# DLRM tower on one core: ten looked-up features, one buffer of gathered rows, subtractions between the one-hot halves

## The diff under test

Ten features are looked up on TensorE and 16 are gathered. Both halves share one row buffer, and the gather of a group of four waits until the transposes of that group of the half before are done; the dense rows likewise. The subtraction reads the upper part of the table directly, without a copy of it in PSUM, and stands between the first two and the last two one-hot columns of a pair. The last chunk's pairs land in the upper part of the first table.

```diff
-SMALL = 9
+SMALL = 10
...
-        rows = [sb(f"rows{n}", [P, (G + 1) * D]) for n in range(Q)]
+        rows = sb("rows", [P, (G + 1) * D])
...
-        last_pairs = rows[0][0:KR + 1, 0:KT * CHUNK].rearrange("r (t n) -> r t n", t=KT)
+        last_pairs = table_hi[0:KR + 1, 0, 0:KT * CHUNK].bitcast(fp32).rearrange("r (t n) -> r t n", t=KT)
...
-        two_psG = pb("psG", [P, 2, 512])
-        two_psM = pb("psM", [P, 2, 2, CHUNK])
-        psG = [two_psG[:, i, :] for i in range(2)]
-        psM = [two_psM[:, i, :, :] for i in range(2)]
-
-        upper_parts = [two_psG[:, :, :].rearrange("p i n -> p (i n)"),
-                       two_psM[:, :, :, :].rearrange("p i k n -> p (i k n)")]
+        psG = [pb(f"psG{i}", [P, 512]) for i in range(2)]
+        psM = [pb(f"psM{i}", [P, 2, CHUNK]) for i in range(2)]
...
-                    if not (isinstance(m, int) and m == 0):
-
-                        pool.wait_ge(t_full, t_fill(m - 1, q, t) + 1)
+                    if not (isinstance(m, int) and m == 0 and q == 0):
+
+                        pool.wait_ge(t_full, t_fill(m, q, t) - NT + 1)
...
                 sp.wait_ge(t_full, t_fill(m, q, NT - 1) + 1)
-                load_dense(m + 1, q)
+                load_dense(*((m, q + 1) if q + 1 < Q else (m + 1, 0)))
...
             def last_step(m, u):
+                sp.wait_ge(t_full, t_fill(m, 0, NT - 1) + 1)
+                load_dense(m, 1)
                 store_half(m - 1, 1 - u, 1, range(S))
...
                 copy(table_hi[:, i, :], staged[i % STAGES][0:KP, :]).then_inc(hi_ready, 1)
-                act.wait_ge(hi_ready, i + 1)
-                if i >= 2:
-
-                    act.wait_ge(lo_ready, i - 1)
-                copy(upper_parts[i % 2][0:KP, :], table_hi[:, i, :].bitcast(fp32)).then_inc(upper_ready, 1)
...
-                dve.wait_ge(upper_ready, i + 1)
-                dve.tensor_tensor(table_lo[:, i, :], staged[i % STAGES][0:KP, :], upper_parts[i % 2][0:KP, :],
+                dve.wait_ge(hi_ready, i + 1)
+                dve.tensor_tensor(table_lo[:, i, :], staged[i % STAGES][0:KP, :], table_hi[:, i, :].bitcast(fp32),
                                   ALU.subtract).then_inc(lo_ready, 1)
...
+            for i in range(2):
+                clear = dve.memset(psG[i][:, :], 0.0)
+            clear.then_inc(products_clear, 1)
             dve.wait_ge(constants_ready, 2)
             for pair in range(NPAIRS):
-                onehots(0, pair, range(0, RING))
+
+                onehots(0, pair, range(0, CS // 2))
                 for i in range(2 * pair, min(2 * pair + 2, SMALL)):
                     split(i)
-                onehots(0, pair, range(RING, CS))
+                onehots(0, pair, range(CS // 2, CS))
...
             def last_step(m, u):
-                dve.wait_ge(t_full, t_fill(m, 0, NT - 1) + 1)
+
+                dve.wait_ge(small_full, small_fill(m, NPAIRS - 1) + 1)
                 dve.memset(last_pairs[:, 0, :], 1.0).then_inc(last_ones_ready, 1)
...
-                            pe.wait_ge(lo_ready, SMALL)
+                            pe.wait_ge(products_clear, 1)
```

More of the change, by code:

```diff
@@ L178, in dlrm_tower @@
         hi_ready = sem("hi_ready")
-        upper_ready = sem("upper_ready")
+        products_clear = sem("products_clear")
         lo_ready = sem("lo_ready")
@@ L275, in gather @@
                             pool.indirect_dma_start(
-                                out=rows[q][:, v * D:(v + 1) * D], out_offset=None, in_=tables[GATHERED[v]],
+                                out=rows[:, v * D:(v + 1) * D], out_offset=None, in_=tables[GATHERED[v]],
                                 in_offset=bass.IndirectOffsetOnAxis(ap=index[:, n, GATHERED[v]:GATHERED[v] + 1], axis=0),
@@ L300, in load_dense @@
                 at = m * CHUNK + q * P
-                sp.dma_start(rows[q][:, G * D:], dense[bass.ds(at, P), :]).then_inc(dense_ready[q], 16)
+                sp.dma_start(rows[:, G * D:], dense[bass.ds(at, P), :]).then_inc(dense_ready[q], 16)
             def load_wanted(m, pair):
@@ L425, in _ @@
                 if pair == 2:
-                    load_dense(0, 1)
                     for q in range(Q):
@@ L671, in transposes @@
                 for v in vs:
-                    last = pe.transpose(psT[bank][:, v % 4 * P:(v % 4 + 1) * P], rows[q][:, v * D:(v + 1) * D], ident[:, :])
+                    last = pe.transpose(psT[bank][:, v % 4 * P:(v % 4 + 1) * P], rows[:, v * D:(v + 1) * D], ident[:, :])
                 last.then_inc(t_full, 1)
```

## The computation

```python
e = jnp.stack([tbl_0[ids[:, 0]], ..., tbl_25[ids[:, 25]]], axis=1)      # 2048 x 26 x 128
sd = jnp.einsum('bfd,bd->bf', e, dense)
ss = jnp.einsum('bfd,bgd->bfg', e, e)
z = jnp.concatenate([dense, sd, ss[:, iu, ju]], axis=1)                 # iu, ju: upper triangle
h = jnp.concatenate([z, dense], axis=1)
h = jnp.maximum(h @ W_top1 + b_top1, 0.0)
h = jnp.maximum(h @ W_top2 + b_top2, 0.0)
y = h @ W_top3
```

## The kernel as it stood

| | before |
|---|---|
| time, median of 3 | 385.4 us |
| profiled execution: time, span | 389.39 us, 387.6 us |
| TensorE busy | 339.3 us (88%) |
| VectorE busy | 194.2 us (50%) |
| ScalarE busy | 193.7 us (50%) |
| GpSimd busy | 259.6 us (67%) |
| mean granted TensorE clock | 0.96 |

### One profiled run, no edit

The page is one execution under the profiler, slowest core; times in us unless marked ns, Lnnn a source line. Parts: engine busy times, 40 slices in busy tenths (PEclk is TensorE's granted clock), DMA queues, the critical chain, the costliest instruction groups (busy, mean ns, idle before and its releaser), DMA issues.

```text
span 387.6 us, 14163 instructions
## 1 busy us (share of the span) xinstructions
PE 339.3 (88%) x6056; PEld 306.1 (79%) x6056; DVE 194.2 (50%) x589; ACT 193.7 (50%) x235; POOL 259.6 (67%) x280
## 2 busy tenths in 40 slices
PE   0456689799899998999899999999999999898767
PEld 0456678799788887989788998889888999787656
DVE  1678689559811785248713873196416852002000
ACT  1687425476614664366615664456355554534211
POOL 6777777777777777777777777777777777730000
PEclk9988699899989999999999999999999999999888
DMA  5999857445672258525542456245533552242120
GB/s 136 241 229 244 175 127 170 98 101 140 127 130 69 75 134 137 112 69 143 137 119 71 114 146 138 71 102 145 137 76 80 130 125 64 65 87 50 29 39 2
DMA packets 58562, 44.43 MB, mean 115 GB/s; under 512 B 37123, under 2 KB 52419, under 8 KB 58504
## 3 DMA queue, kind: packets, MB, share of 16 engines
q1 hardware_dynamic: 48172, 25.46, 31.3%
q0 software_dynamic: 8704, 17.84, 17.4%
q10 hardware_dynamic: 1628, 0.26, 0.4%
HBM read 37.78 MB, written 5.76 MB: 112 GB/s over the span
## 4 chain that ended last, share of the span: by engine, by line
PE 61%; DMA 17%; SPq 9%; issue 5%; ACT 4%; DVE 2%; ACTq 1%; POOL 1%
PE psL L649 26%; PE psM L730 10%; PE psG L700 8%; DMA pairs<-products 7%; DMA products<-gram 7%; PE psM L737 6%; PE psT L672 5%; SPq L226 4%; SPq L241 4%; PE psM L726 4%; DMA rows<-in_tbl,index 2%; ACT vec L452 2%; PE psM L742 1%; ACT gram L452 1%; DVE onehot L598 1%
## 5 line engine op out<-in xcount | busy, mean ns | idle before, releaser
L275 POOL DMA_INDIRECT rows<-in_tbl,index x272 | 258.5, 950 | 83.6 <-issue 79.5
L598 DVE TENSOR_SCALAR onehot<-wanted,row_of 125x256 fp32r<-125x256 int32 x576 | 180.8, 384 | 136.8 <-PE psL L649 128.0
L649 PE MATMUL psL<-onehot,table_hi 125*128 125x256 f32 x576 | 154.2, 303 | 12.7 <-issue 7.1
L649 PE MATMUL psL<-onehot,table_lo 125*128 125x256 f32 x576 | 146.5, 290 | 0.0
L649 PEld LDWEIGHTS psL<-onehot,table_hi 125*128 125x128 f32 x576 | 114.6, 199 | 15.6 <-issue 7.4
L649 PEld LDWEIGHTS psL<-onehot,table_lo 125*128 125x128 f32 x576 | 114.6, 199 | 0.4 <-issue 0.4
L452 ACT ACTIVATE vec<-psT 128x512 f32<-128x512 f32 (+1 forms) x78 | 87.7, 1124 | 41.2 <-PE psT L672 41.1
L452 ACT ACTIVATE vec<-psL 128x512 f32<-128x512 f32 (+1 forms) x40 | 44.4, 1109 | 46.9 <-PE psL L649 45.2
L700 PEld LDWEIGHTS psG<-vec 128*27 128x27 f32 x4096 | 46.0, 104 | 23.3 <-issue 18.2
L700 PE MATMUL psG<-vec 128*27 128x26 f32 x4096 | 55.1, 192 | 7.4 <-issue 5.6
L672 PE MATMUL psT<-ident,rows 128*128 128x128 f32 x288 | 45.2, 274 | 15.0 <-DMA rows<-in_tbl,index 15.0
(11 more groups left out here) (28 smaller groups left out, 74.9 us busy)
## 6 DMA issues: line engine op xcount, KB each, us to landing
wanted<-in_small_ids SPq DMA_DIRECT2D x32, 256.0 KB, 6.6
rows<-in_tbl,index POOLq DMA_INDIRECT x272, 2.5
products<-gram SPq DMA_DIRECT2D x24, 175.5 KB
vec<-in_tbl SPq DMA_DIRECT2D x6, 448.0 KB
pairs<-products SPq DMA_DIRECT2D x18, 104.0 KB
products<-gram SPq DMA_DIRECT2D x14, 87.8 KB
rows<-in_r_dense_features SPq DMA_DIRECT2D x16, 64.0 KB
wanted<-in_small_ids SPq DMA_DIRECT2D x8, 128.0 KB
```

The source lines that it names most:

```text
L275: pool.indirect_dma_start(out=rows[q][:, v * D:(v + 1) * D], out_offset=None, in_=tables[GATHERED[v]], in_offset=bass.IndirectOffsetOnAxis ...
L598: last = dve.tensor_scalar(onehot[:, c % RING, k, f, :], wanted[0:KP, slot, f, :], row_of[0:KP, o:o + 1], None, ALU.is_equal)
L649: last = pe.matmul(psL[bank][:, f * CHUNK:(f + 1) * CHUNK], part[:, 2 * pair + f, o * D:(o + 1) * D], onehot[:, c % RING, k, f, :], start= ...
```

## Measured

Run time went up by 1.4%.

The changed kernel takes 391.57 us (median of 4 runs, 390.68 to 393.21), the kernel before 386.55 us (median of 4). The ratio is 1.014, with a 95% interval of 1.0093 to 1.0187: about 5 us slower. The profiled execution took 391.26 us, its span is 389.0 us.

A forecast was written before the change was run, and what follows sets the result against it. The prediction took TensorE as the limit after the start and VectorE in it; 385.4 + 10.5 - 2 + 0 + 1 gave about 394.5, set at 393 us with more work hidden, range 385 to 399.

The forecast's parts named there:

- Sixteen matmuls more and two transposes fewer, net 1.5 us a step: In the seven look-ahead steps on TensorE: 16 matmuls add 2.08 us, two transposes return 0.54 us; about 10.5 us total.
- 2 us of it are absorbed by the wait for the pairs: Half the new matmuls stand behind the last product batch, filling the first layer's 6.5 us DRAM wait; 2 us taken back.
- The start is worth zero: At the start on VectorE: three pairs gain about 3 us, the fifth pair's second feature costs about 3 us.
- The single row buffer costs nothing: On GpSimd: 16 gathers take about 19.5 us, less than the half chunk of some 20 us, so no cost.
- 1 us for the dense load that stands ahead of the stores at the end: At the end, the dense load stands ahead of the half chunk's stores: 1 us added.
- The way to a faster kernel: Start gains all its gap, 4 us in each of four pairs, absorbed wait whole: 378 us; chance of faster 0.12.

## Looking back

### Why the prediction was right, and where it was not

The forecast was 393 us from 385.4, 7.6 us or 2.0% more; measured were 391.57 us from 386.55, 5.0 us more (ratio 1.014). The main cause is the one it named: TensorE's added matmuls in the steps. With the tenth feature's 16 matmuls left out of the seven steps the kernel took 388.28 us against 388.27 us for the kernel before (ratio 1.001, interval 0.9964 to 1.0056), where the change as a whole has 1.014 (1.0093 to 1.0187). All the rest of the change together thus comes to nothing that can be told, near what the sum had. But that is in part luck: the start, put at zero, was 5.2 us shorter, the stretch after it, put at no cost, 3.9 us longer, and the added work in the steps was put at 8.5 us where the matmuls came to 5. (The terms as stated also add up to 394.9 us, not 394.5.)

- *Sixteen matmuls more and two transposes fewer, net 1.5 us a step.* Near right in the steps at whose end TensorE does not wait: 40.1 and 40.5 us before, 41.4 to 41.9 us after, so about 1.3 us. The parts were off, and their errors cancel: the 16 matmuls came to 1.86 us more than the 8 and 8 that had stood there, and not 2.08, and two transposes to 0.22 us in a step, and not 0.54, which was the price of the first ones at the start.
- *2 us of it are absorbed by the wait for the pairs.* The mechanism was right, the size too small. That wait fell by 4.0 us (6.5 to 2.5), and with the 16 matmuls left out only 5 us of 13 came back, since TensorE then waited on the way of the products through DRAM: its chain goes through the stores and loads again, with steps of up to 42.6 us. Before, that round trip and TensorE shared the limit; after, from 148 us to 338 us, the chain is TensorE alone. Without the added matmuls the five steps took 41.1 us in the mean, though those without a wait took only 40.1 and 40.7, and with them 41.8 us: they cost mostly what goes beyond a step that was already held up.
- *The start is worth zero.* This step failed. It set a gain of 3 us in three pairs against 3 us for the tenth feature. The price of a comparison was taken from the page's mean of 384 ns, which holds the steps as well; back to back in the start it is 0.31 us (16 in 5.02 us), and a pair takes 7.3 us, not 8.4. The first products start 9.2 us earlier when the changed start is put into the nine-feature kernel (57.68 to 48.46 us), and 5.2 us earlier with ten features (52.46 us): the gain was 9.2 us and not 3, the tenth feature's cost there 4.0. With the order alone undone the changed kernel's ratio rose from 1.014 to 1.0345, some 8 us. That the subtraction no longer reads PSUM is not the cause: it takes 1.20 us from SBUF and 1.21 us from PSUM. The Trainium skill, "VectorE: DVE Perf Modes", section "The perf-mode tier table", has a `tensor_tensor` on fp32, such as this subtraction, at the same single rate from either memory; the two traces agree.
- *The single row buffer costs nothing.* This fails too, in the stretch after the start. The prediction compared rates, 16 gathers in 19.5 us against a half chunk of some 20 us, and overlooked that the first step and a half hold no network, so that their halves are shorter, and that GpSimd loses its lead at the hand-over from the first half to the second: it waited 6.42 us for the first group to be freed, and TensorE then waited 3.77 us for rows at 98.6 us. That stretch took 53.17 us in place of 49.32. With every group of rows given a buffer for each half, one profiled execution reached the first network 4.0 us earlier, and its span was 385.4 us; the timed runs (ratio 1.0132, interval 1.0028 to 1.0237) can't confirm that. So the wait is shown, and its worth in time is open.
- *1 us for the dense load that stands ahead of the stores at the end.* Nothing of it is seen: the last stage took 48.16 us after and 48.51 us before.
- *The way to a faster kernel* was that the start gains 4 us in each of four pairs. About 2 us a pair came (9.5 to 7.3), and the end did not follow. With the changed start alone, nine features and two row buffers, the kernel was not faster at all (ratio 1.0069, 1.0011 to 1.0128), though its first products came 9.2 us earlier. GpSimd's gathers, 34 a chunk at 1.25 us, take 42.5 us, more than TensorE's step of 40.1 to 40.5 us. The prediction put GpSimd below TensorE by its busy time, 30.25 of 40 us, but its 272 gathers run without a gap from 2.65 to 342.83 us in the kernel before, and to 345.79 us with the changed start. TensorE did not wait for them before, as it began its steps 9 us later. With two gathers a chunk left out the same kernel came to 0.9911 (0.9859 to 0.9962). So at nine features a shorter start is mostly lost to gathers; the rest goes, by the waits for pairs that grew from 4.7 to 6.6 us, in part to the round trip through DRAM, which no run takes away.

What stays open: the profiled execution of the kernel before was 2.8 us over its median, so the 1.4 us between the two spans is less than the 5 us between the times, and which stage of before was the longer one in that execution is not known. How the 5 us divide between the stages is therefore read from kernels that change one part, not from the two spans.

### What to carry to other kernels

When work moves from one engine to another, list every loop that runs near the step's length (here TensorE's 40.1 to 40.5 us, the gathers' 42.5 us, the steps of 40.9 to 44.0 us that waited for pairs from DRAM): added work costs mostly what exceeds the longest of them (5 us of 13 here), and a saving brings only the distance to the next. Count an engine's issue time with its busy time: GpSimd, busy for 67% of the span, had no time to spare up to its last gather at 342.83 us. A stage in which one engine chases another can be shortened by order alone, as here by setting the subtractions between the halves of the one-hot columns; but a shorter start also takes the lead from the engine that runs ahead, so ask what that engine will be late for. Price an operation from the stretch in which it limits, not from the page's mean over all stretches.

### What was not expected of the hardware

Some gathers whose issue met a subtraction took longer on GpSimd. Gathers of the changed kernel that took more than 1.9 us (start us, us, instruction, idle before):

```profile
21.90 1.96 POOL L271 DMA_INDIRECT rows<-in_tbl,index  x1 [0.31 <-issue]
...
29.17 1.96 POOL L271 DMA_INDIRECT rows<-in_tbl,index  x1 [0.30 <-issue]
...
36.43 1.97 POOL L271 DMA_INDIRECT rows<-in_tbl,index  x1 [0.30 <-issue]
...
43.70 1.96 POOL L271 DMA_INDIRECT rows<-in_tbl,index  x1 [0.30 <-issue]
```

VectorE subtracts twice in a row there, with both operands in SBUF (20.63 to 23.04, 27.91 to 30.31, 35.17 to 37.57, 42.44 to 44.84 us). Each long gather started 0.06 to 0.07 us after the start of the second subtraction and ended 0.82 us after its end, 1.0 us more than the usual 0.94 us. The gather that started 0.01 to 0.02 us after the start of the first subtraction took 0.94 to 0.95 us each time, and that subtraction 1.27 us in place of 1.21. In the kernel before, whose subtractions read one operand from PSUM, the gathers between 23 and 45 us took 0.94 to 0.95 us wherever they met one; the one long gather of its start, 1.42 us at 52.75 us, met the addition of the two dense weights (52.67 to 53.36 us), which reads both from SBUF. The Trainium skill, "SBUF — State Buffer", section "Who interferes with whom", says that a VectorE instruction with two SBUF inputs contends with a GpSimd instruction that reads SBUF, and that issue order decides which of the two blocks. The long gathers agree, about 1 us for each pair of subtractions; the ones that started with the first subtraction were not held.

TensorE's granted clock was lower where its gaps were longer: 0.80 in the mean between 25 and 60 us before, with idle stretches of 3.3 to 3.9 us between the first pairs, and 0.90 after, with 0.8 to 3.1 us. In the start a look-up matmul follows the last one after 0.21 us in some stretches and after 0.12 us in others, the lower and the higher of the clock's two levels (1.2 and 2.4 GHz).
